# Second layer of a transformer kernel: the Gelu values held once in f32 and multiplied with ternary weights in f32, in place of an f32r part and an f32r rest

**Profiler page.** How to read it: one execution, slowest core, us unless ns; L and a number is a source line. 1 busy time by engine, 2 the same in 40 slices (tenths; PEclk the granted TensorE clock), 3 DMA queues, 4 the chain that set the end, 5 groups by cost and what they waited for, 6 DMA issues and landing times. The chain is left out here.

```text
span 1423.9 us, 22391 instructions
## 1 busy us (share of the span) xinstructions
PE 1238.0 (87%) x7632; PEld 918.6 (65%) x7632; DVE 908.7 (64%) x1517; ACT 662.0 (46%) x1391; POOL 704.6 (49%) x701
## 2 busy tenths in 40 slices
PE   3968859999999999999999989989975879788785
PEld 3746747776677777777777767667753455555552
DVE  5488955564555566555788886677655755657454
ACT  2332324443544544544444445656524637474552
POOL 1335744544544454454566667666833615243234
PEclk9878789999999999999999999999987879889796
DMA  7000011211311121121013113323310000000001
GB/s 240 1 1 1 2 54 52 99 50 50 100 48 49 55 94 65 56 78 52 26 38 126 39 36 64 41 27 68 41 23 0 1 0 1 1 1 1 0 2 59
DMA packets 27790, 62.04 MB, mean 44 GB/s; under 512 B 5585, under 2 KB 12242, under 8 KB 27314
## 3 DMA queue, kind: packets, MB, share of 16 engines
q1 hardware_dynamic: 18690, 38.58, 8.1%
q0 software_dynamic: 7712, 20.98, 7.0%
q10 hardware_dynamic: 1296, 1.36, 0.3%
HBM read 52.51 MB, written 8.39 MB: 43 GB/s over the span
## 5 line engine op out<-in xcount | busy, mean ns | idle before, releaser
L517 POOL TENSOR_SCALAR pr<-pr,rl 128x128 f32<-128x128 f32 (+3 forms) x256 | 220.7, 874 | 2.4 <-DVE rl L980 1.6
L651 ACT ACTIVATE pr<-ps,nmax 128x128 f32<-128x128 f32 (+3 forms) x256 | 132.0, 524 | 151.8 <-DVE nmax L965 138.1
L510 POOL TENSOR_TENSOR qs<-qs,rope_q 128x512 f32<-128x512 f32 x64 | 82.8, 1294 | 232.4 <-ACT qs L664 232.4
L1460 PE MATMUL ps<-kr,qr 128*128 128x128 f32 (+3 forms) x512 | 181.3, 477 | 0.0
L1517 PE MATMUL ps<-pT,vt 128*128 128x512 f32 (+3 forms) x512 | 160.7, 457 | 12.4 <-DVE pT L1008 10.5
L1517 PEld LDWEIGHTS ps<-pT,vt 128*128 128x128 f32 x512 | 99.0, 200 | 72.6 <-issue 38.5
L1446 PE MATMUL ps<-wo,ctxT 128*128 128x256 f32 x512 | 129.9, 399 | 10.8 <-DVE acc L943 10.2
L965 DVE TENSOR_REDUCE nmax<-ps 128x1 f32<-128x128 f32 (+3 forms) x256 | 114.6, 485 | 38.7 <-PE ps L1461 33.2
L577 POOL TENSOR_SCALAR_AFFINE_SELECT sq<-sq 128x512 f32<-128x512 f32 (+1 forms) x48 | 51.4, 1071 | 176.1 <-ACT sq L719 176.1
L975 DVE TENSOR_TENSOR qr<-ps,rope_q 128x512 f32<-128x512 f32 x64 | 44.1, 689 | 134.1 <-PE ps L1308 59.9
L684 ACT COPY ctxT<-ps 128x512 f32<-128x512 f32 x64 | 37.5, 585 | 197.1 <-PE ps L1517 197.1
(11 more groups left out here) (225 smaller groups left out, 3013.6 us busy)
## 6 DMA issues: line engine op xcount, KB each, us to landing
wgu<-in_wgu SPq DMA_DIRECT2D x32, 384.0 KB, 3.3
wraw<-in_wqkv SPq DMA_DIRECT2D x9, 768.0 KB, 4.5
wdn<-in_wdn SPq DMA_DIRECT2D x32, 192.0 KB, 3.3
expert_rows<-eo POOLq DMA_DIRECT2D x32, 128.0 KB, 3.0
acc<-in_x SPq DMA_DIRECT2D x4, 512.0 KB, 5.9
xn_rows<-xn SPq DMA_DIRECT2D x4, 512.0 KB, 3.4
wo<-in_wo SPq DMA_DIRECT2D x8, 256.0 KB, 2.6
grow<-expert_rows,slot POOLq DMA_INDIRECT x96, 3.8
```

The source lines that it names most:

```text
L510: nc.gpsimd.tensor_tensor(t[:], t[:], table[:, 1, :], ALU.mult).then_inc(crossed, 1)
L517: nc.gpsimd.tensor_scalar(row, row, rl[:, qb:qb + 1], 1.0, ALU.mult, ALU.mult).then_inc(norm_rdy, 1)
L651: nc.scalar.activation(pr[(j - 1) % 2][:, c:c + n], ps[:, 3 * 512 + c:3 * 512 + c + n], ACT.Exp, bias=nmax[:, qb:qb + 1], accum_out=lsum[: ...
L1460: mm(ps[:, 3 * 512 + c:3 * 512 + c + n], qr[:, qb * P:(qb + 1) * P], kr[:, 0:n], start=True, stop=False)
```

**Starting point.**

| | before |
|---|---|
| median of 3 runs | 1427.93 us (1423.15 to 1430.33) |
| profiled execution, its own time | 1425.56 us |
| its span | 1423.9 us |
| granted TensorE clock, mean over the span | 0.92 |
| TensorE matmuls busy | 1238.0 us (87%) |
| VectorE busy | 908.7 us (64%) |
| GpSimd busy | 704.6 us (49%) |
| ScalarE busy | 662.0 us (46%) |

**Computes.**

```python
def ternarize(W, threshold):
    absW = jnp.abs(W)
    delta = threshold * jnp.max(absW)
    mask = absW > delta
    n = jnp.maximum(jnp.sum(mask), 1)
    alpha = jnp.sum(jnp.where(mask, absW, 0.0)) / n
    Wt = alpha * jnp.sign(W) * mask
    return W + jax.lax.stop_gradient(Wt - W)

def ternary_linear(x, W, b, threshold=THRESHOLD):
    Wq = ternarize(W, threshold)
    return jnp.einsum('bsd,hd->bsh', x, Wq) + b
...
h = gelu(ternary_linear(x, W1, b1))      # 256 -> 1024
y = ternary_linear(h, W2, b2)            # 1024 -> 256
out = fp4_activation(y)                  # one scale for the whole tensor
```

**Patch.** The two f32 tiles `hf` and the two f32r tiles `h_hi` and `h_lo` go; one f32 tile `hid1` holds the Gelu's values. ScalarE applies one Gelu a chunk instead of two, GpSimd's 32 subtractions and their semaphore go, and ScalarE waits before the first chunk of a sequence until the last y product of the sequence before is made. TensorE does one f32 matmul call a chunk and row tile in place of two f32r calls, with `t2` read as f32, and waits for the last three chunks' banks to be taken.

```diff
--- before.py
+++ after.py
@@ -313,9 +313,7 @@
         rden = sb("rden", [P, 4 * ST])
         on = sb("on", [P, ST, D])
         oT = sb("oT", [P, KC, S])
-        hf = [sb(f"hf{n}", [P, S]) for n in range(2)]
-        h_hi = sb("h_hi", [P, FC, S], F32R)
-        h_lo = sb("h_lo", [P, FC, S], F32R)
+        hid1 = sb("hid1", [P, FC, S])
         ymax = sb("ymax", [P, 8])
         layer1.close()
 
@@ -345,7 +343,7 @@
         taken = {RING_AT + n: sem(f"bank{RING_AT + n}_taken") for n in range(RING)}
         veps1_rdy, rstd1_rdy, xnb_rdy, x1_hi = (sem(n) for n in ("veps1_rdy", "rstd1_rdy", "xnb_rdy", "x1_hi"))
         roped1, summed1, hvar_rdy, hstd_rdy, qk_norm = (sem(n) for n in ("roped1", "summed1", "hvar_rdy", "hstd_rdy", "qk_norm"))
-        ones_set, eps_set, h_split = sem("ones_set"), sem("eps_set"), sem("h_split")
+        ones_set, eps_set = sem("ones_set"), sem("eps_set")
         s1_ps, sq_rdy, sq_cut, a_rdy, a_act, a_used = (sem(n) for n in ("s1_ps", "sq_rdy", "sq_cut", "a_rdy", "a_act", "a_used"))
         osb_rdy, rden_rdy, on_rdy = sem("osb_rdy"), sem("rden_rdy"), sem("on_rdy")
         ymax_rdy, scale_rdy = sem("ymax_rdy"), sem("scale_rdy")
@@ -576,10 +574,6 @@
                 pool.wait_ge(sq_rdy, squares_before(g + 1))
                 nc.gpsimd.affine_select(out=s, in_=s, compare_op=ALU.is_ge, fill=0.0, base=0, pattern=[[0, 4], [0, blocks], [1, P]], channel_multiplier=-1).then_inc(sq_cut, 1)
 
-            def split_hidden(b, c):
-                product_taken(pool, ("hid", b, c))
-                nc.gpsimd.tensor_tensor(h_lo[:, c, :], hf[c % 2][:], low(h_hi[:, c, :]), ALU.subtract).then_inc(h_split, 1)
-
             set_values(0)
             for t in range(ST):
                 sum_halves(0, t)
@@ -590,8 +584,6 @@
                     if s == 1 and b < B - 1:
                         row_deviation(b + 1)
                     for task in step_tasks(b, s):
-                        if task[0] == "hid":
-                            split_hidden(b, task[2])
                         if task[0] == "qk":
                             sum_halves(b + 1, task[2])
             y, r = seq_rows(xn, POOLS_ROWS), seq_rows(acc, POOLS_ROWS)
@@ -745,10 +737,9 @@
                     nc.scalar.copy(oT[:, task[2], :], bank(m)).then_inc(taken[m], 1)
                 else:
                     c = task[2]
-                    need(act, h_split, FC * b + c - 1)
-
-                    nc.scalar.activation(hf[c % 2][:], bank(m), ACT.Gelu, bias=b1[:, c:c + 1], scale=tern[:, 0, 7:8])
-                    nc.scalar.activation(h_hi[:, c, :], bank(m), ACT.Gelu, bias=b1[:, c:c + 1], scale=tern[:, 0, 7:8]).then_inc(taken[m], 1)
+                    if b and c == 0:
+                        product_made(act, ("y", b - 1, 1))
+                    nc.scalar.activation(hid1[:, c, :], bank(m), ACT.Gelu, bias=b1[:, c:c + 1], scale=tern[:, 0, 7:8]).then_inc(taken[m], 1)
 
             def head_deviation(b):
                 act.wait_ge(hvar_rdy, b + 1)
@@ -1576,12 +1567,12 @@
                         mm(o, w, xTb_hi[:, kc, :], start=kc == 0, stop=False)
                         last = mm(o, w, xTb_lo[:, kc, :], start=False, stop=kc == KC - 1)
                 elif kind == "y":
-                    pe.wait_ge(h_split, FC * (b + 1))
+                    for c in range(FC - RING, FC):
+                        product_taken(pe, ("hid", b, c))
                     for i in range(2):
                         t = 2 * task[2] + i
                         for c in range(FC):
-                            mm(o[:, i * D:(i + 1) * D], h_hi[:, c, t * P:(t + 1) * P], t2[:, c, :], start=c == 0, stop=False)
-                            last = mm(o[:, i * D:(i + 1) * D], h_lo[:, c, t * P:(t + 1) * P], t2[:, c, :], start=False, stop=c == FC - 1)
+                            last = mm(o[:, i * D:(i + 1) * D], hid1[:, c, t * P:(t + 1) * P], low(t2[:, c, :]), start=c == 0, stop=c == FC - 1)
                 elif kind == "back":
                     pe.wait_ge(osb_rdy, GROUPS * b + task[2] + 1)
                     for t in range(ST):
```

**Forecast.** The prediction took TensorE to bound the second layer: about 24 us added by y's f32 calls, less about 9 us of relief on ScalarE and GpSimd, gives +15 us, 1443 us, with a range from 1433 to 1451 us.

**After the run.** The kernel now needs 1.1% more time.

The kernel with the change takes 1438.53 us (median of 20 runs, 1430.58 to 1448.57), against 1423.16 us before (20 runs, 1409.65 to 1430.33): a ratio of 1.011, 95% interval 1.0087 to 1.0134. It is slower by 15.4 us. A later comparison on one chip gave 1.0073 (1.0041 to 1.0104), 10.4 us; it is told with the experiments.

A forecast was written before the change was run, and what follows sets the result against it.

The forecast's parts named there:

- The cost of the f32 calls: Second layer's y product on TensorE: f32 calls at 0.41 us against 0.24 us a pair, about 24 us over eight tasks.
- The single step at full clock: A y task of 16 calls in the second layer: grows from 3.8 to 6.6 us, by 2.8 us.
- Nothing of it hidden: Behind the y tasks: none of the 24 us is hidden, as the head statistics on VectorE stand behind y's evacuation.
- The prediction's opening: Second layer: TensorE is the limit, rarely idles, and its idle time mostly ends on ScalarE or VectorE; no size given.
- The relief: Second layer: one Gelu a chunk less on ScalarE and no subtraction on GpSimd take away about 9 us in all.
- the copy behind the Gelus: ScalarE's copy that TensorE waits for: two Gelus fewer bring it 1.3 us earlier, saving 2.2 us a sequence.
- GpSimd's queue: Score cuts on GpSimd no longer stand behind subtractions, which takes off some further TensorE waits; no separate size given.
- step 4: Second layer: TensorE's wait of 0.88 us for ScalarE's copy behind the Gelus, counted as 0.9 us saved a sequence.
- the way to the other side: Hidden products: the clock rises sooner without the step 1 wait, giving back 5 to 6 us a sequence, ending near 1428 us.
- step 1 wait: Second layer, low clock: TensorE waits 1.81 us for ScalarE's copy behind the Gelus; 1.3 us counted as saved a sequence.
- The net: Whole kernel, all of it from the second layer: +24 - 9 = +15 us, slower by over 0.5% with chance 0.86.

**Why the prediction was right, and the term that was mis-sized.**

The change makes the kernel slower because TensorE, which is the limit in the second layer, takes 1.6 times as long over the second product (62.6 us against 38.7). With the f32 calls alone, ScalarE and GpSimd working as before, the kernel is 24.7 us slower (ratio 1.0173, 1.0126 to 1.0221). With the work of ScalarE and GpSimd gone alone, the product at its old pace (a kernel that leaves the rest out), it is 16.4 us faster (0.9885, 0.9853 to 0.9916). The two together give about 8 us; measured were 15.4 us (1.0087 to 1.0134) and, in a second comparison, 10.4 us (1.0041 to 1.0104).

- **The cost of the f32 calls: right.** The prediction read the pace of f32 from another product of the same shape, 0.41 us a call against 0.24 us for a pair of f32r calls, and came to 24 us for eight tasks. The first y task of a sequence went from 3.95 to 7.10 us, 0.44 us a call. The second one, at a low clock, went from 6.19 to 8.00 us in one sequence and from about 6.0 to 9.5 us in two. All eight went from 38.7 to 62.6 us, 23.9 us more. The single step at full clock was put at 2.8 us and was 3.15, as a call took 0.44 us and not 0.41; the one low-clock task that grew by 1.8 us and not 3 to 3.5 made up for part of that. The Trainium skill, page "FP8 and Floating Point Precision", section "TensorE Precision Notes", says that true FP32 takes four passes through the array. This case's trace comes near it: 0.444 us a call of 256 columns against 0.123 us for one f32r call, a factor of 3.6.
- **Nothing of it hidden: right but for 0.65 us.** The wait of 4.79 us between the two y tasks and the one of 2.48 us behind them are unchanged to a hundredth, though the tasks grew by 1.8 to 3.6 us. They end on VectorE's head statistics, or on ScalarE behind these, which stand behind the evacuation of y, so they move along with it. An idle stretch right behind a product isn't slack when its releaser waits for that product. Only in the last sequence did a wait of 0.65 us behind the first y task go. The prediction's opening, that TensorE rarely idles in this layer, was too strong: it idled 62 of 335 us before. It is the limit all the same: with the f32 calls alone y took 24.6 us more and the layer 27.3 us more.
- **The relief: right in kind, too small in size.** This is the term that was mis-sized. The prediction took 9 us: 2.2 us a sequence for the copy behind the Gelus, and the rest from GpSimd's queue. The removal alone brought 16.4 us, and 17.2 us in the second layer of its trace. In the first pair of traces of the two kernels the second layer grew by 8.0 us and its y tasks by 23.9, so the relief there was 15.9 us. In a middle sequence the copy came 1.3 us earlier and a wait of 0.9 us in step 4 went, 2.2 us together, just as the prediction said. What was left out of the sum was the clock. The prediction had this only as the way to the other side: before, TensorE came out of the step 1 wait of 1.91 us at a granted clock of 0.55, and the hidden products behind it ran at half pace; after, the wait was 0.41 us and the clock stayed at 1.00. From that wait to the next one that both kernels have, the steps took 34.4 us instead of 36.6, 0.9 us of it from the step 4 wait and 1.3 us from the clock. That makes 3.5 us in each of the last two sequences, and the second one gained 5.1 us. The prediction's way to the other side had put it at 5 to 6 us a sequence and the end at no change. The first sequence, for which the prediction named no wait, gained 4.3 us: a wait of 2.60 us for a fourth power from ScalarE fell to 0.96 us, and two smaller ones of 0.97 and 0.75 us went.
- **The clock behind the wait.** That the clock is kept by the shorter wait, and not by the longer y tasks, shows in the two halves of the change. With the f32 calls alone the step 1 waits were 1.84 to 1.92 us and the clock fell in all three; with the product at its old pace and the waits at 0.57 to 0.61 us it stayed up in all three. But a wait of this length doesn't always cost the clock: in a second trace of the kernel before, it stayed at 1.00 behind two of three such waits (2.04 and 2.01 us). So this term belongs to some executions and not to all. The Trainium skill, page "TensorE: Matmul & The Clock Gate", section "What's actually happening", says that the throttled state is the default and activity releases it. The first traces agree, with 0.55 behind the wait of 1.91 us and 1.00 behind the wait of 0.41 us; the 1.00 behind the wait of 2.04 us shows that idling for so long need not bring the lower level back.
- **GpSimd's part: it adds little to ScalarE's.** The prediction credited the freed GpSimd queue with some of the relief. With the 32 subtractions put back into the changed kernel the waits for the copy stayed at 0.42 us and none, and the kernel was at 1.0051 (1.0012 to 1.0090), no slower than with the full change, though the second layer of its one trace was 3.4 us longer. With the second Gelu alone put back the waits were at 1.88 and 0.88 us again, and the kernel at 1.0171 (1.0137 to 1.0205), hardly faster than with both put back (1.0173). Its trace keeps 4.9 us of the relief, all in the first sequence, where the wait for the fourth power was 1.36 us and not 2.60. There either part alone gives most of the relief (51.95 us up to the first y task without the subtraction, 50.78 without the second Gelu, 50.50 without both, 56.79 with both), so the two don't add up. These are single traces, and the whole times don't separate them. So 45 us less busy time on GpSimd (704.6 to 659.2) bought a few microseconds at most, and 20 us less on ScalarE (662.0 to 642.3) most of the relief.
- **The net: in part luck.** 15 us were predicted and 15.4 measured, but in the second layer, where the prediction put all of it, the two pairs of traces give only 8.0 and 10.8 us; a relief of 16 against a cost of 25 gives 8 to 9. The rest lies in the first layer, whose code the change leaves alone: it ended 5 to 6 us later with the change in both pairs of traces, but for the same code its end also lay anywhere from 1083.5 to 1097.6 us across the kernels of this study, and one point within it moved by 9.6 us between two traces of the changed kernel. The intervals of the two comparisons overlap from 1.0087 to 1.0104. Whether the change reaches into the first layer at all stays open. The relief was forecast some 7 us too small, and a gap of 5 to 6 us that nobody forecast made up for it; that the forecast hit the middle is luck to this extent.

**What to carry to other kernels.**

Two f32r calls with a part and a rest are cheaper on TensorE than one f32 call (0.25 against 0.44 us for 256 columns here), so where TensorE is the limit, the split pays as long as the work of the engines that make it costs less; here that work cost 16 us and the f32 calls 25. When work is taken off an engine, count for each wait that it ends both the wait itself and what the pace of TensorE behind it may gain. An in-order engine's work matters by what stands behind it in its queue: the larger saving, on GpSimd, was worth a few microseconds at most, and the smaller, on ScalarE ahead of one copy, most of the relief.

**What the runs showed of the hardware.**

The size of the clock effect had not been expected. With a wait of 0.41 us in place of 1.91 TensorE kept its full clock, 1.00 against 0.55, and the products behind the wait took 1.3 us less in turn, nearly the worth of the wait again. Over the eight traces, the clock fell in or right behind 10 of the 12 step 1 waits of 1.8 to 2.5 us and behind none of the 12 waits of 0.4 to 1.2 us. What sets the two exceptions apart is not shown.

The clock also makes single tasks of the same kernel differ between its sequences: the second y task of the changed kernel took 8.00, 9.52 and 9.54 us behind the same wait of 4.79 us. At full clock one f32r call of 256 columns was passed every 0.123 us and one f32 call every 0.444 us.
